# Issuing the row-maxima transfers of an attention kernel from ScalarE's queue instead of SyncE's

### What does this kernel compute?

```python
q, k = _apply_rope(q, cos, sin), _apply_rope(k, cos, sin)
scores = jnp.einsum('bhqd,bhkd->bhqk', q, k) / jnp.sqrt(hd)
scores = jnp.where(causal, scores, -jnp.inf)
attn = jax.nn.softmax(scores, axis=-1)
y = jnp.einsum('bhqk,bhkd->bhqd', attn, v)
...
y = y + jnp.einsum('bhqk,xhkd->bhqd', ascores, av)        # adapter of 10 rows
x = _layernorm(x + jnp.einsum('btc,oc->bto', y, w_proj))
...
x = _layernorm(x + base_out + delta * SCALING)
```

### What does the change do?

`load_rows` moves from SyncE's program to ScalarE's: the four transfers of group 0 are issued behind ScalarE's preparation of the adapter, those of group g + 1 behind the fifth of the ten exponentials of group g. The waits and semaphores are the same. SyncE's program goes on from the keys to the weights without them.

```diff
+ROWS_BEHIND = 4
...
-            def load_rows(g):
-
-                sp.wait_ge(S("rows_copied"), g + 1)
-                for hh in range(HG):
-                    sp.dma_start(qst[KR:KX, HG * g + hh].rearrange("s (j q) -> s j q", q=QB),
-                                 mrow[g % 2][:, QB * hh:QB * (hh + 1)]).then_inc(S(f"rows{g % 4}_ld"), 16)
-
...
             load_keys(1)
-            load_rows(0)
 
             sp.wait_ge(S("value_full"), KB)
             sp.wait_ge(S("adapter_v_full"), 1)
             load_weight(0)
             for g in range(NG):
-                if g < NG - 1:
-                    load_rows(g + 1)
                 if g == 2:
...
             act.wait_ge(S("adapter_v_full"), 1)
 
+            def load_rows(g):
+
+                act.wait_ge(S("rows_copied"), g + 1)
+                for hh in range(HG):
+                    act.dma_start(qst[KR:KX, HG * g + hh].rearrange("s (j q) -> s j q", q=QB),
+                                  mrow[g % 2][:, QB * hh:QB * (hh + 1)]).then_inc(S(f"rows{g % 4}_ld"), 16)
+
+            load_rows(0)
+
...
                     if g in LOW_IN and i < len(LOW_IN[g][1]):
                         high_weight(LOW_IN[g][0], LOW_IN[g][1][i])
+                    if g < NG - 1 and i == ROWS_BEHIND:
+                        load_rows(g + 1)
                     if g == NG - 1 and i in TURNED_BEHIND:
                         high_y(TURNED_BEHIND[i])
```

### Where does the old version spend its time?

The page is one execution under the profiler, slowest core; times in us unless marked ns, Lnnn a source line. Parts: engine busy times, 40 slices in busy tenths (PEclk is TensorE's granted clock), DMA queues, the critical chain, the costliest instruction groups (busy, mean ns, idle before and its releaser), DMA issues.

```text
span 240.6 us, 3889 instructions; the slowest of 8 cores (232.5 to 240.6 us)
## 1 busy us (share of the span) xinstructions
PE 190.8 (79%) x1478; PEld 136.6 (57%) x1478; DVE 147.3 (61%) x361; ACT 97.6 (41%) x174; POOL 95.6 (40%) x123
## 2 busy tenths in 40 slices
PE   8995998199969995029999559990999989698990
PEld 8883986087658674026554325450555568586860
DVE  0464999998866964017879536871472154977175
ACT  3683077025532122016557443850568954222000
POOL 4251377657700009101528605661163336324700
PEclk9999799679967999755599968995599999799998
DMA  5996075199899999950009970499106410000002
GB/s 134 316 247 226 0 185 184 76 166 133 148 110 100 185 178 124 121 153 1 3 1 129 135 179 3 67 122 154 36 3 184 168 48 0 4 0 0 0 3 87
DMA packets 17559, 24.74 MB, mean 103 GB/s; under 512 B 3588, under 2 KB 8324, under 8 KB 17412
## 3 DMA queue, kind: packets, MB, share of 16 engines
q1 hardware_dynamic: 17540, 24.49, 54.5%
HBM read 19.93 MB, written 4.46 MB: 101 GB/s over the span
## 4 chain that ended last, share of the span: by engine, by line
PE 37%; DMA 23%; DVE 22%; SPq 5%; issue 5%; POOL 4%; ACT 3%; POOLq 0%; DVEq 0%; ACTq 0%
DMA qst<-mrow 14%; PE ps L1101 8%; PE ps L1065 8%; PE ps L1115 7%; DMA wq_raw<-in_wqT 6%; PE ps L263 4%; PE ps L265 4%; PE ps L264 3%; DVE wvl L718 3%; DMA q_parts_d<-parts 3%; DVE swap L698 3%; SPq L338 2%; DVE swap L696 2%; DVE turn L695 2%; DVE ps L774 2%
## 5 line engine op out<-in xcount | busy, mean ns | idle before, releaser
L630 ACT ACTIVATE pt<-ps 128x480 f32<-128x480 f32 (+1 forms) x80 | 44.1, 559 | 50.4 <-PE ps L1101 50.1
L1101 PE MATMUL ps<-qst,kst 98*128 98x224 bf16 (+7 forms) x256 | 34.5, 252 | 24.3 <-DMA qst<-mrow 24.3
L774 DVE CUSTOM_DVE_ANT_0 ps<-ps,cmask 128x128 f32<-128x128 f32 (+3 forms) x64 | 30.5, 509 | 34.5 <-PE ps L1065 34.4
L418 POOL TENSOR_SCALAR_AFFINE_SELECT pt<-pt 128x128 f32<-128x128 f32 x64 | 18.0, 308 | 61.8 <-ACT pt L630 61.8
L1065 PE MATMUL ps<-khr,qbd 128*128 128x512 f32 (+2 forms) x96 | 39.3, 467 | 2.7 <-ACT vb L548 2.0
L1101 PEld LDWEIGHTS ps<-qst,kst 98*128 98x128 bf16 x256 | 16.4, 106 | 37.8 <-issue 20.2
L1115 PE MATMUL ps<-pt,vb 128*32 128x32 f32 (+7 forms) x512 | 30.0, 315 | 1.1 <-ACT yts L605 0.7
L776 DVE TENSOR_REDUCE mx<-ps 128x1 f32<-128x512 f32 x32 | 21.9, 690 | 9.3 <-PE ps L1065 8.5
L1065 PEld LDWEIGHTS ps<-khr,qbd 128*128 128x128 f32 x96 | 20.1, 233 | 8.5 <-DVE mx L774 3.6
L263 PE MATMUL ps<-wvh,xh 128*128 128x512 f32 x32 | 14.3, 447 | 6.2 <-DVE wvl L718 6.2
L403 POOL TENSOR_TENSOR turn<-turn,swap 128x1024 f32<-128x1024 f32 x4 | 12.4, 3094 | 16.7 <-DVE swap L698 16.7
(11 more groups left out here) (169 smaller groups left out, 376.1 us busy)
## 6 DMA issues: line engine op xcount, KB each, us to landing
kst<-k_parts_d SPq DMA_DIRECT2D x24, 256.0 KB, 11.5
k_parts_d<-parts SPq DMA_DIRECT2D x4, 768.0 KB, 11.1
x_raw<-in_xT SPq DMA_DIRECT2D x8, 256.0 KB, 7.3
wbl_raw<-in_B_T SPq DMA_DIRECT2D x2, 1024.0 KB, 5.4
qst<-q_parts_d SPq DMA_DIRECT2D x6, 256.0 KB, 10.5
wk_raw<-in_wkT SPq DMA_DIRECT2D x4, 256.0 KB, 6.5
wq_raw<-in_wqT SPq DMA_DIRECT2D x1, 1024.0 KB, 13.9
cs<-in_cs SPq DMA_DIRECT2D x1, 1024.0 KB, 15.6
```

What stands on the lines that cost most here:

```text
L418: gp.affine_select(out=blk, in_=blk, compare_op=ALU.is_ge, fill=0.0, base=SHARE - 1, pattern=[[0, HG], [SHARE, QB]], channel_multiplier=-1 ...
L630: act.activation(dst, src, ACT.Exp, scale=float(HD) ** -0.5).then_inc(S("exp_done"), 1)
L774: last = ve.tensor_tensor_reduce(blk, blk, cmask[:, BANK - nk * P:], 1.0, NEG, ALU.add, ALU.max, m[:, 0, qb:qb + 1])
L1101: last = pe.matmul(out[:, col:col + WIDTH[kb]], kst[a % 2][0:KX, h, P * kb:P * (kb + 1)], qst[0:KX, TH * a + h, QB * kb:NQ], start=True, s ...
```

### How fast was the old version?

| | |
|---|---|
| time of the kernel, median of 3 runs | 239.87 us (238.29 to 240.31) |
| profiled execution, span of the slowest core (core 1) | 240.6 us |
| spans of the 8 cores in it | 232.5 to 240.6 us |
| mean granted TensorE clock, die 0 and die 1 | 0.886 and 0.894 |
| busy: PE, DVE, ACT, POOL | 190.8, 147.3, 97.6, 95.6 us |
| chain that ended last, share of the DMA qst<-mrow | 14% |
| groups 0 to 7 of heads | from 106.5 us to about 196 us |

### What was predicted before the run?

The prediction took TensorE, waiting for row maxima to land, to bound the eight head groups. Its terms, -7 - 9 - 4.5 + 3 + 1.7 = -16 us, gave 224 us, range 216 to 232.

### Faster or slower?

New time over old: 1.0445, so slower.

The changed kernel takes 250.94 us (median of 4 runs, 250.01 to 252.22) against 240.09 us for the kernel before in the same comparison; ratio 1.0445, 95% interval 1.0393 to 1.0498. It is 4.5% slower, some 11 us; the prediction was 224 us. Every ratio here leaves out executions in which one die took over 1% longer than the other at a lower clock, or the kernel over 1.5% more than its fastest, while a median is of all executions.

A forecast was written before the change was run, and what follows sets the result against it.

The forecast's parts named there:

- On ScalarE's queue the rows pass the keys: Waits before groups 0, 3 and 5: rows issued by ScalarE land before SyncE's earlier keys, saving 7, 4 and 5 us.
- strongest counter-case: Shared DMA engines: rows still come only after the keys, waits stay, ScalarE's issues add 3 to 5 us; slower: 0.07.
- Shorter waits give clock back: TensorE after the three waits: it runs at 0.50 of its clock there; shorter waits return about 1.5 us each, 4.5 us.
- ScalarE's issues cost 4.7 us: ScalarE's program: 2.6 us of issue per group, counted as 0.5 us for each of six groups plus 1.7 us in group 6.
- the rows' landings bound the groups: Head groups, paced by TensorE: none starts scores until its row maxima land; TensorE idles 24.3 us on these landings.

### Why was the prediction wrong?

**The main cause.** The row maxima (the small transfers that each group of heads waits for) were not served ahead of the bulk issued before them, on whatever queue, and the change put more bulk before them. Before, SyncE's program stopped for the rows and issued weights 0, 1 and 3 behind them; afterwards it did not. So 1 MB of weight 0 went out before the rows of group 0, 1 MB of weight 1 (on top of 1.5 MB of keys) before those of group 3, low-rank and router weights, bias and input (672 KB) before those of group 5, and 1 MB of weight 3 (on top of weight 2) before those of group 7. TensorE's waits on rows rose from a mean of 21.5 us per core to 28.4 us: 1.1, 2.4, 1.2 and 2.3 us more before groups 0, 3, 5 and 7. The first of these lies within the spread between cores (8.6 to 14.6 us). With this order alone, and every transfer still on SyncE, the kernel took 251.95 us, a ratio of 1.0446 (1.0350 to 1.0542), where the change itself had 1.0445. With the rows on ScalarE and the old order kept, it took 1.0057 (1.0010 to 1.0103) of the time before.

**"On ScalarE's queue the rows pass the keys": the step that failed.** The prediction took 16 us from it (7 us before group 0, 9 us before groups 3 and 5). In the changed kernel the rows of group 3 were issued from 131.36 us, keys and weight from 126.38 us, and between 133 and 141 us 537 packets of SyncE's queue went through and none of ScalarE's. The rows of group 0 were issued from 92.05 us, later than by SyncE before (89.25 us), had no packet before 102 us, and the group started at 107.02 us instead of 106.49 us, where 99.5 us was expected. With rows on ScalarE and the old order kept, the waits were 21.2 us on the slowest core and group 3 started 15.7 us behind the first issue of the keys, 15.5 us before: a queue of its own gained nothing. Issued from GpSimd, the rows stayed behind the keys as well: 479 packets of SyncE's in 7 us, none of the rows. It does agree once mainly the weight was left: from 142 to 144 us 364 packets of SyncE's queue and 44 of ScalarE's went through side by side. Whether the rows stood ready for the engines during the keys, no run shows, so why the keys hold them is open.

**The evidence was in the profile of before.** Through the three waits of the kernel before, the DMA engines were busy at 0.98, 1.08 and 1.14 of their time (93.5 to 106.5, 135.9 to 141.1 and 162.4 to 168.5 us), which hinted that SyncE's queue was not what was short. It was no proof: in the changed kernel the rows did move at a share of 1.0, beside the weight (142 to 144 us). The prediction named rows that come only after the keys as its strongest counter-case, at 244 us, and gave slower no more than 0.07. It also undersized it: it counted only ScalarE's issues as a cost, and left out, as a term at nothing, what SyncE would issue earlier once it no longer stopped for the rows. With that order alone the ratio was 1.0446, so the term is the loss, as closely as the intervals tell.

**Shorter waits give clock back.** The prediction took 4.5 us for it. In the change no wait that mattered got shorter, and group 3 behind a wait of 8.5 us took 11.6 us at a mean granted clock of 0.75, as before (11.4 us at 0.76). Where the waits did vanish, with the keys issued in halves, the groups from 126 us on took 10.5 us each at a granted clock of 0.81: faster than the 11.4 us behind a wait, slower than the 9.9 us of the group that had run undisturbed before (126.04 us to the wait at 135.90 us). The two durations that the prediction compared, 11.1 and 9.3 us, are stretches that leave out a part of each group; from start to start the difference is 1.5 us and not 1.8 us.

**ScalarE's issues cost 4.7 us.** Oversized. With the order kept, rows on ScalarE cost 0.57% (0.10 to 1.03%), 1.4 us of 243.9 us. Each group's four issues do take the 2.58 us of ScalarE's program that were counted. What shows of them on TensorE of the slowest core is one wait of 0.5 us there, 0.8 us in the changed kernel, in group 6, where the prediction had put 1.7 us (0.8 to 1.8 us in all on the 8 cores of the changed kernel). That the three score banks hide the rest fits this, but no run varies them.

**What the wait was worth.** That the rows' landings bound the groups was right. With the same bytes on SyncE, the keys issued as three transfers ahead of the rows and three behind them, and weight 1 earlier, all waits for rows but the first vanished and the kernel took 232.28 us against 243.93 us, a ratio of 0.9548 (0.9472 to 0.9625). The gain that the prediction sought lay in the order, not in the queue; how much of it belongs to the halves and how much to the earlier weight was not separated.

### What carries over to other kernels?

A small transfer that gates the next stage can wait for the bulk issued ahead of it on another engine's queue too, as it did here on three: bring it forward by issuing bulk behind it or in pieces that are through before the next small one, and do not count on another issuer. When a wait or an issue leaves an engine's program, read what that program now issues earlier, since its order was what kept the small transfer in front. A DMA share near 1.0 during the wait is a warning that a second queue may not help, though not a proof.

### What did the runs show of the hardware?

- Keys held back the rows issued behind them over three queues: with SyncE's keys in flight, rows from ScalarE had no packet for 8 us (133 to 141 us), rows from GpSimd none for 7 us (130.8 to 137.8 us); on idle engines rows issued from 111.09 us showed packets before 113 us. On SyncE's queue itself they were no sooner: behind keys and weight group 3 started 18.7 us after the first issue of the keys, from ScalarE 18.8 us, from GpSimd (core 3) 17.4 us.
- A 1 MB weight held them less strictly: from ScalarE the rows moved beside it (364 and 44 packets from 142 to 144 us), and from GpSimd all but one of their packets were through with 0.51 MB of it still to come.
- Keys go slowly through full engines: 0.97 MB in 8 us with the engines' share above 1.0, while 0.93 MB, mostly weight, took 4.2 us. So 1.5 MB of keys hold up a transfer behind them longer than their bytes suggest. Why they go slowly was not looked into.
- Without waits TensorE ran whole groups at a granted clock of 0.81, between its levels of 0.50 and 1.00; in that comparison the kernel before had most of its cores at 0.80 to 0.83 too, so this is not put down to the missing waits.
